# A prologue of its own for the first image's eight groups, with x asked for ahead and two patch tables

## What was changed

`iterate` starts at iteration 8. Ahead of it every engine runs a `prologue` of 10 steps in its own order. In the prologue five places hold x (`xa`, `xb`, `outT` and the two halves of `ygot`), raw rows alternate between `xt` and `x1`, normalized rows between `acc` and `z`, and table stores have a semaphore per parity. The patch table becomes two tensors, each with its four borders zeroed, in place of one whose second half was filled with zeros. The convolution weights are loaded ahead of the last group's table rows, the expert weights behind them, each with a semaphore of its own.

```diff
-    table = nc.dram_tensor("patch_table", (min(images, TABLES) * TH * TW, ENT), F32, kind="Internal").ap()
+    tables = [nc.dram_tensor(f"patch_table{k}", (TH * TW, ENT), F32, kind="Internal").ap() for k in range(TABLES)]
...
+        x_ahead = [xa[:], xb[:], outT[:]] + [
+            ygot[:, k].rearrange("p t c -> p (t c)").rearrange("p (k n) -> p k n", k=CC) for k in range(TOP)]
...
+        def xt_of(a):
+            return x1[:] if a < LAG_B and a % 2 else xt[:]
         def xn_of(a):
-            return acc if a < LAG_B else xt
+            return xt[:] if a >= LAG_B else z[:, 1, :, 0:C] if a % 2 else acc[:]
...
         def iterate(body):
-            for i in range(last):
+            for i in range(LAG_B, last):
                 body(i, active(i))
+        def prologue(first, then, rest):
+            for i in range(LAG_B + 2):
+                first(i, i < LAG_B)
+                then(i - 1, 0 <= i - 1 < LAG_B)
+                rest(i - 3, 0 <= i - 3 < LAG_B - LAG_P)
...
# SyncE
+            def bring_in(a):
+                if a >= AHEAD:
+                    sp.wait_ge(s_a_tok, 2 * (a - AHEAD + 1) if a < LAG_B else 2 * a)
+                sp.dma_start(xa_of(a), xg[a]).then_inc(s_xa[place_of(a)], 16)
+            def keep_table(a):
+                sp.wait_ge(s_a_norm, a + 1)
...
+            def prepare():
+                bring_in(0)
+                sp.dma_start(ident[:], ident_c).then_inc(s_ident, 16)
+                sp.dma_start(inner[:], inner_c).then_inc(s_ident, 16)
+                bring_in(1)
+                sp.wait_ge(s_offw0, 1)
+                for cc in range(CC):
+                    for ky in range(3):
+                        sp.dma_start(offw[:, cc, ky, :, 0:OFF], off_w[:, cc, ky]).then_inc(s_const, 16)
+                bring_in(2)
+                keep_table(0)
+                for dst, src in CONSTS:
+                    sp.dma_start(dst[:], src).then_inc(s_const, 16)
...
+                for a in range(3, LAG_B):
+                    bring_in(a)
+                    keep_table(a - 2)
...
+                keep_table(LAG_B - 2)
+                for k in range(TAPS):
+                    sp.dma_start(convw[:, k], conv_w[:, k]).then_inc(s_convw, 16)
+                sp.wait_ge(s_a_tok, 2 * LAG_B)
+                sp.dma_start(xb[:], xg[0]).then_inc(s_xb, 16)
+                keep_table(LAG_B - 1)
+                for dst, src in WEIGHTS:
+                    sp.dma_start(dst, src).then_inc(s_weights, 16)
...
-                    if images > 1 and on["P"] and not on["X"]:
-                        for n in (0, 1) if i == LAG_P else (i - LAG_P + 1,):
-                            piece = TH * TW // FILLS
-                            rows = table[bass.ds(TH * TW + piece * n, piece), :]
-                            sp.dma_start(rows.rearrange("(x y) e -> x y e", x=TH),
-                                         zeros[0:TH, 0:ENT].unsqueeze(1).broadcast_to([TH, piece // TH, ENT])).then_inc(s_pad, 16)
...
# ScalarE
+            def keep(a, on):
+                if a - 3 >= 0:
+                    squash_mask(a - 3)
+                if 0 <= a - 2 < LAG_B - LAG_P:
+                    shift_columns(a - 2)
+                if on:
+                    keep_rows(a, 0)
+                    keep_rows(a, 1)
...
# VectorE
+            def bring_in(a, on):
+                if a - 4 >= 0:
+                    for _ in take_offsets(a - 4):
+                        pass
+                if on:
+                    channel_stats(a)
+                if a - 4 >= 0:
+                    for part in (place_samples(a - 4), place_weights(a - 4)):
+                        for _ in part:
+                            pass
+                if on:
+                    norm_channels(a)
...
# TensorE
+            def bring_in(a, on):
+                if a - 4 >= 0:
+                    turn_offsets(a - 4)
+                if on:
+                    turn_channels(a, 0)
+                    turn_channels(a, 1)
+            def back(a, on):
+                if on:
+                    turn_back(a, 0)
+                    turn_back(a, 1)
+            def offsets(p, on):
+                if on:
+                    offset_conv(p, 0)
+                    offset_conv(p, 1)
```

More of the change, by code:

```diff
@@ L38 @@
 TABLES = 2
+AHEAD = 5
 CHUNKS = (3, 4, 4, 4, 4, 4, 3, 2, 2, 2)
@@ L231, in build, with place_of, xa_of, uses_of @@
         outT = sb("outT", [PT, CC, GT])
+        x_ahead = [xa[:], xb[:], outT[:]] + [
+            ygot[:, k].rearrange("p t c -> p (t c)").rearrange("p (k n) -> p k n", k=CC) for k in range(TOP)]
+        def place_of(a):
+            return a % AHEAD if a < LAG_B else 0
+        def xa_of(a):
+            return x_ahead[place_of(a)]
+        def uses_of(a):
+            return sum(place_of(k) == place_of(a) for k in range(a + 1))
+        def xt_of(a):
+            return x1[:] if a < LAG_B and a % 2 else xt[:]
         def xn_of(a):
-            return acc if a < LAG_B else xt
+            return xt[:] if a >= LAG_B else z[:, 1, :, 0:C] if a % 2 else acc[:]
+        def stored(a):
+            return 64 * (a // 2 + 1)
         ps_t = [bank(f"ps_t{i}", [PT, 2, CC, PT]) for i in range(2)]
@@ L249, in build @@
         s_pad = sem("s_pad")
-        s_xa = sem("s_xa")
+        s_xa = [sem(f"s_xa{i}") for i in range(AHEAD)]
         s_xb = sem("s_xb")
-        s_tab = sem("s_tab")
+        s_tab = [sem(f"s_tab{i}") for i in range(2)]
         s_out = sem("s_out")
@@ L319, in build @@
         TOPS, RANKED, TABLE = 21, 17, 19
-        WEIGHTS = [(convw[:, k], conv_w[:, k]) for k in range(TAPS)]
-        WEIGHTS += [(w1s[:, e], w1[:, e]) for e in range(E)] + [(w2s[:], w2)]
+        WEIGHTS = [(w1s[:, e], w1[:, e]) for e in range(E)] + [(w2s[:], w2)]
         CONSTS = [(convb, conv_b.partition_broadcast(PT)), (rw, router_w),
@@ new lines, in bring_in @@
+            def bring_in(a):
[4 more added lines that the diff above has]
+                sp.wait_ge(s_a_norm, a + 1)
+                entries = tables[a // GPI % TABLES].rearrange("(y x) e -> y x e", x=TW)
+                for half in range(2):
+                    for r in range(2):
+                        y = a % GPI * ROWS + (r + 1 - half)
+                        dst = entries[bass.ds(y, TILES, 2), 1:HW + 1, half * C:(half + 1) * C]
+                        sp.dma_start(dst.rearrange("t x c -> x t c"),
+                                     xn_of(a)[HW * r:HW * r + HW]).then_inc(s_tab[a % 2], 16)
@@ L446, in body @@
                 for j in range(PAIRS):
-                    if j == 0:
-                        prepare()
+                    if j == 0 and on["A"]:
+                        bring_in(a)
                     if (b := block_at(i, j, STORED)) is not None:
@@ L462, in body @@
                         sp.dma_start(out[o], outT[:]).then_inc(s_out, 16)
+            prepare()
             iterate(body)
             sp.wait_ge(s_out, 16 * groups)
-            sp.wait_ge(s_tab, 64 * groups)
+            sp.wait_ge(s_tab[0], stored(groups - 2))
+            sp.wait_ge(s_tab[1], stored(groups - 1))
             sp.wait_ge(s_pad, 16 * N_PAD)
@@ L541, in body @@
                     return
-                pool.wait_ge(s_tab, 64 * GPI * (g // GPI) + 64 * GPI)
+                for parity in range(2):
+                    pool.wait_ge(s_tab[parity], stored(g // GPI * GPI + GPI - 2 + parity))
                 pool.wait_ge(s_pad, 16 * N_PAD)
@@ L561, in body @@
                         collect((s - 21) // 2)
+            for a in range(LAG_B):
+                rsqrt_channels(a)
             iterate(body)
@@ L567, in _, with take_channels @@
             experts = {}
+            def take_channels(a, q):
+                act.wait_ge(s_a_tok, 2 * a + q + 1)
+                if a < LAG_B:
+                    act.wait_ge(s_a_norm, count(a - 1))
+                else:
+                    act.wait_ge(s_a_norm, a)
+                if a > LAG_B:
+                    act.wait_ge(s_tab[(a - 1) % 2], stored(a - 1))
+                    act.wait_ge(s_a_back, 2 * a)
+                nc.scalar.copy(xt_of(a)[:, 2 * q:2 * q + 2].rearrange("p t c -> p (t c)"),
+                               (ps_conv[q] if a < LAG_B else ps_m)[:]).then_inc(s_a_raw, 1)
@@ new lines, in keep_rows @@
+            def keep_rows(a, q):
+                act.wait_ge(s_a_back, 2 * a + q + 1)
+                if a == 0:
+                    act.wait_ge(s_zero, 2)
+                    act.wait_ge(s_ident, 32)
+                act.wait_ge(s_p_conv, count(a - 1))
+                half = (ps_m[:] if a >= LAG_B else ps_t[q][:].rearrange("p h c t -> p (h c t)")).rearrange(
+                    "p (c r w) -> p c r w", c=CC, w=HW)
+                at, row, edge = ((a - 1) % CRING, CROWS - 1, 0) if q == 0 else ((a + 1) % CRING, 0, 3)
+                nc.scalar.activation(chan[:, :, at, row], half[:, :, edge], ACT.Copy,
+                                     scale=inner[:, q, bass.ds(a, 1)])
```

(174 more changed lines are left out.)

187 lines of the change are left out of this document (49 added, 138 removed).

## The program it belongs to

```python
x = x + _L0_conv_ref(_ln_c(x), L0_conv_weight, L0_conv_bias, L0_conv_p_weight, L0_conv_p_bias)
t = _to_tokens(x)
t = t + _L0_ffn_ref(_ln_t(t), L0_ffn_router_w, L0_ffn_w1, L0_ffn_b1, L0_ffn_w2, L0_ffn_b2)
# _deform_forward, for each of 9 taps
pout = _conv2d(x, p_weight, p_bias)            # 27 channels: offsets dy, dx and a mask
py = base_y + ki + dy; px = base_x + kj + dx
sampled = bilinear(x, py, px) * sigmoid(mask)  # 4 neighbours
out = einsum('bckhw,ock->bohw', sampled, w) + bias
```

## Where the time went without the edit

| | |
|---|---|
| median of 3 runs | 3187.9 us (3187.24 to 3188.69) |
| time of the profiled execution | 3188.84 us |
| its span | 3186.9 us |
| PE busy | 2608.5 us (82%) |
| DVE busy | 2144.5 us (67%) |
| POOL busy | 1927.1 us (60%) |
| DMA | 876.55 MB, mean 275 GB/s |
| mean granted TensorE clock | 0.936 |

### Its profile

One profiled execution on the slowest core, in us unless ns is written; L12 is line 12 of the kernel. 1 busy time (PEld: TensorE's weight loads), 2 busy tenths in 40 slices (PEclk: granted clock), 3 DMA queues, 4 the chain that ended last, 5 costly groups with the idle time before them and its releaser, 6 DMA issues.

```text
span 3186.9 us, 54148 instructions
## 1 busy us (share of the span) xinstructions
PE 2608.5 (82%) x14164; PEld 2103.9 (66%) x14164; DVE 2144.5 (67%) x6795; ACT 1505.2 (47%) x3547; POOL 1927.1 (60%) x1842
## 2 busy tenths in 40 slices
PE   2458787998789897988788897999798889888776
PEld 1237565777577775777677776777677777777662
DVE  1259787777777786777777786777767777775322
ACT  1235444555355554555355554555455455554441
POOL 1047776556776657666766666666766666665314
PEclk8679988999899998999999998999899999999995
DMA  7369887888898888888898888888889888986433
GB/s 219 115 224 343 311 316 277 286 293 291 279 320 292 302 276 309 300 299 290 271 326 288 301 294 304 308 310 299 272 300 314 284 307 294 309 295 209 144 114 117
DMA packets 348341, 876.55 MB, mean 275 GB/s; under 512 B 45888, under 2 KB 162632, under 8 KB 347916
## 3 DMA queue, kind: packets, MB, share of 16 engines
q0 software_dynamic: 193664, 684.44, 62.2%
q1 hardware_dynamic: 154380, 188.67, 17.8%
HBM read 723.90 MB, written 149.04 MB: 274 GB/s over the span
## 4 chain that ended last, share of the span: by engine, by line
PE 56%; DVE 11%; POOL 9%; issue 9%; DMA 7%; ACT 4%; SPq 1%; ACTq 0%; DVEq 0%; POOLq 0%
PE ps_conv L1047 18%; PE ps_y L1087 10%; PE ps_f L1067 9%; DVE samp L735 5%; POOL patch L549 5%; PE ps_t L1023 5%; DMA patch<-patch_table,idx_ring 4%; PE ps_m L1146 4%; POOL z_rows L501 2%; PE ps_n L1195 2%; PE ps_f L1058 2%; ACT zinT L609 2%; DMA xa<-xg 1%; PE ps_n L1131 1%; SPq L427 1%
## 5 line engine op out<-in xcount | busy, mean ns | idle before, releaser
L735 DVE SCALAR_TENSOR_TENSOR samp<-patch,w_ring,samp 128x256 f32<-128x256 f32 x3456 | 1502.9, 477 | 432.3 <-ACT samp L581 429.0
L549 POOL DMA_INDIRECT patch<-patch_table,idx_ring x1152 | 1233.9, 1071 | 763.6 <-DVE samp L735 502.7
L1047 PE MATMUL ps_conv<-convw,sampT 128*128 128x256 f32 x4608 | 1158.9, 395 | 74.9 <-ACT sampT L588 74.7
L1047 PEld LDWEIGHTS ps_conv<-convw,sampT 128*128 128x128 f32 x4608 | 866.9, 199 | 185.4 <-ACT sampT L588 84.3
L581 ACT ACTIVATE samp<-patch,w_ring 128x256 f32<-128x256 f32 x1152 | 542.7, 512 | 351.9 <-DMA patch<-patch_table,idx_ring 335.7
L1087 PE MATMUL ps_y<-w2s,hT 128*128 x1304 | 360.7, 400 | 163.5 <-DVE yout L766 89.0
L588 ACT COPY sampT<-ps_t 128x512 f32<-128x512 f32 x576 | 337.5, 586 | 330.3 <-PE ps_t L1023 328.5
L1067 PE MATMUL ps_f<-zinT,w1e 128*128 128x128 f32 x2400 | 337.5, 285 | 99.6 <-ACT zinT L609 99.6
L1067 PEld LDWEIGHTS ps_f<-zinT,w1e 128*128 128x128 f32 x2400 | 309.0, 194 | 143.9 <-ACT zinT L609 135.3
L1023 PE MATMUL ps_t<-ident,samp 128*128 128x128 f32 x2304 | 361.9, 281 | 44.8 <-DVE samp L735 44.6
L1087 PEld LDWEIGHTS ps_y<-w2s,hT 128*128 128x128 f32 x1304 | 229.6, 193 | 238.3 <-issue 217.2
(11 more groups left out here) (147 smaller groups left out, 2094.2 us busy)
## 6 DMA issues: line engine op xcount, KB each, us to landing
zin<-z_rows SPq DMA_DIRECT2D x326, 136.0 KB
y_rows<-yout SPq DMA_DIRECT2D x326, 128.0 KB
patch_table<-xt SPq DMA_DIRECT2D x96, 256.0 KB
patch<-patch_table,idx_ring POOLq DMA_INDIRECT x1152, 6.3
xa<-xg SPq DMA_DIRECT2D x32, 512.0 KB, 7.9
xb<-xg SPq DMA_DIRECT2D x32, 512.0 KB
out<-outT SPq DMA_DIRECT2D x32, 512.0 KB, 4.9
patch_table<-zeros SPq DMA_DIRECT2D x6, 1430.0 KB
```

Source lines behind the costliest of these rows:

```text
L549: nc.gpsimd.indirect_dma_start(patch[:, n % GRING], None, table, bass.IndirectOffsetOnAxis(idx_ring[:, g % RING, s:s + 1], 0)).then_inc(s_ ...
L735: ins = nc.vector.scalar_tensor_tensor(samp[:, n % SRING], src, w_ring[:, g % RING, c, s:s + 1], samp[:, n % SRING], ALU.mult, ALU.add)
L1047: ins = nc.tensor.matmul(dst, sampT[:, j % TRING, h, cc], convw[:, k, cc], start=False, stop=(k == TAPS - 1 and cc == CC - 1), skip_group_ ...
```

## On the chip

New time over old: 0.972, so faster.

The kernel after takes 3100.3 us, median of 4 runs (3098.65 to 3101.95), beside 3188.3 us for the kernel before in the same session. The ratio is 0.972, 95% interval 0.9706 to 0.9734, so 88 us less. The prediction was 3100 us.

What follows compares the result with a forecast made beforehand. The prediction took the serial group steps before the first gather as the bound: that gather moves from 194 to about 100 us, so 3187.9 - 94 + 6 (expert weights) = 3100 us, range 3078 to 3126.

Steps and rivals of the forecast that it cites:

- The wait for x leaves the chain: Ahead of the first gather: x requested up to five groups ahead takes its request and wait (6.11 us) off each group's chain.
- Two buffers for raw and normalized rows let the groups overlap: Ahead of the first gather: with x asked for ahead and two buffers each, stages of different groups overlap; no separate size.
- A step is 12.4 us, set by TensorE's order and the shifts: Per group before the loop: transposes 2 x 1.97, convolution 5.75, three shifts of about 0.58, some 1 us besides; formerly 24.2.
- The expert weights give back half of 11 to 12 us: First gathers of the loop: 4 MB of weights loading beside them cost 11 to 12 us in full, half counted, 6 us.
- The sum: Whole kernel: 3187.9 us less 94 gained ahead of the first gather, plus 6 given back, makes 3100 us.
- That the prologue was limited by its traffic: Follow-up rival, not in the prediction: traffic is the prologue's main cost; removing it alone saves over 20 us; no chance given.
- The other side: Whole loop: two table tensors make gathers 4% slower, about 120 us, time 3220 us; chance of slower by over 0.2% 0.025.

## Afterwards

### Why the time fell by 88 us, and where the prediction was right and wrong

**The main cause.** Stage B of the loop may gather only when all eight groups of the first image are in the table, so the start of the first gather sets everything behind it. It moved from 194.0 to 92.4 us, since the steps of one group, which ran one after another in 24.2 us, now overlap in 10.5 us. The starts of the first gather split this, each change measured by itself or on top of another:

| kernel | first gather | time against before |
|---|---|---|
| before | 194.0 us | 1 |
| before, zeros and weights out of the prologue | 179.7 us | 0.9987 |
| before, x asked for one group ahead | 148.1 us | 0.9841 |
| before, both | 140.2 us | 0.9859 |
| after, x asked for behind the store | 140.7 us | 0.9869 |
| after, single raw and normalized buffers | 95.9 us | 0.971 |
| after | 92.4 us | 0.972 |

Two changes carry it. The request for x ahead of the table store is worth 46 us alone in the old kernel, and taking it out of the new one costs 48 us. Less traffic on top of it brings the first gather another 7.9 us forward, and nothing in the time. The new order, in which VectorE takes offsets four groups behind and TensorE convolves three behind, with x further ahead, comes with the remaining 48 us (140.2 to 92.4). That part was not taken apart by runs, except that the second buffers are 3.6 us of it; that the order carries the rest is read from the traces. In the trace of the old kernel with both changes no step from its third group on waits for x, so x further ahead has nothing to shorten there. The 48 us lie in two places of the two traces: the third group is normalized at 20.3 us in place of 48.8, since it no longer waits for the first convolution and so for the constants, and the five steps from there take 63 us in place of 83. The row of the kernel after:

```profile
20.29 1.38 DVE L802 TENSOR_SCALAR acc<-xt,mv_a,rs_a 128x256 f32<-128x256 f32 x4 [1.53 <-issue]
```

**"The wait for x leaves the chain": right.** It was 3.1 us of store issues and 5 to 6 us of load in each step, and both came back when x was asked for behind the store again.

**"Two buffers for raw and normalized rows let the groups overlap": wrong as a reason.** With one buffer each the first gather came 3.6 us later and the kernel took 0.971 of the time before, the same as with two (0.972). Of the 3.6 us, 1.1 were left at the sixth group and 0.1 at the last gather. From the fifth group on no normalization of that run waits for a table store (the third and the fourth do), and its four steps from 46.4 us take 10.1 us in the mean: there the one normalized buffer is free again before it is wanted. What overlaps the groups is the order, once x is there.

**"A step is 12.4 us, set by TensorE's order and the shifts": the mechanism right, the size too large.** The four steps measured 10.5 us in the mean. The term that was too large is the two sets of transposes: counted at 2 x 1.97 = 3.94 us, they take 1.8 to 3.4 in the chain; the convolution, counted at 5.75, takes 5.2 to 5.9. The 1.97 us is a time at the lower level of TensorE's clock. In the old kernel TensorE stood idle for 7.4 us, waiting for x, ahead of these transposes, and the granted clock in them was 0.50, that is 1.2 GHz; in the new one, in the step where two sets take 0.88 and 0.91 us, it was 1.00, that is 2.4 GHz. The first row is of the kernel before, the second of the kernel after (window, us, busy us of PE, PEld, DVE, ACT and POOL, granted clock, DMA share, GB/s):

```profile
149.22:151.19 1.97, 1.97 (x9) 1.97 (x10) 0.00 (x0) 0.59 (x1) 0.00 (x0) 0.50 0.84 295
55.20:57.00 1.80, 1.80 (x17) 1.72 (x16) 0.81 (x3) 1.80 (x5) 0.00 (x0) 1.00 0.98 244
```

In the other three of the four steps the granted clock over the transposes was 0.52 to 0.61 and they took 2.8 to 3.4 us. So a part of what the new order saves is clock. The first gather, forecast at 100 us, came at 92.4, 7.6 us earlier: the first groups took 31.9 us where 30 were counted, the five steps 52.9 where 62 were, and the last store with its issue 7.6 where 8 were.

**"The expert weights give back half of 11 to 12 us": the mechanism right, the size too small.** The gain of 101.6 us at the first gather is 94.4 at the second group and 91.6 at the sixth: 10 us, where 11 to 12 us are the full price of 4 MB at 336 to 384 GB/s. Loading the weights one iteration later moved the loss into the second and third group, and the sixth group's gathers started at the same time within 0.3 us. The old kernel with the traffic taken out of its prologue, the expert weights among it, started its first gather 14.3 us earlier and the sixth group's 3.5. The old kernel with only x ahead still loads the weights in its prologue, and its 45.9 us at the first gather were 48.1 at the sixth group; with the weights moved behind the prologue too, 53.8 became 47.9. So the loop's first groups, with the DMA engines at 0.9 and more, paid 8 to 11 us for these bytes, nearly in full, and of the two places tried it did not matter which.

**The sum.** The two size errors nearly cancelled: 7.6 us more gained ahead of the loop, and 13.4 us given back by the last gather where 6 were counted. That the forecast of 3100 us was met within 1 us is luck. The 3.4 us given back between the sixth group and the last gather are no more than what kernels with the same loop there differ by: 1.4 us given back with the expert weights later, 5.2 with x behind the store, 7.2 gained in the old kernel with the traffic alone. Their cause was not sought and stays open.

**What fell besides.** That the prologue was limited by its traffic: with 8.4 MB of zeros gone and the weights moved, the old kernel's first gather came 14.3 us earlier and its time was 0.9987 of before (0.9974 to 1.0001). One step of seven was held up by traffic; the others waited for one another.

**The other side**, slower gathers from two table tensors, did not come: a gather takes 1078 ns on GpSimd beside 1071, and 6.2 us from issue to landing beside 6.3.

### What to carry to other kernels

Where a loop waits for a stage that must be complete, time that stage by the step of one item. Asking for the input ahead and putting a dependent part some items behind in program order can be worth the same, 46 to 48 us each here, while a second buffer is worth only what the chain shows waiting for it, 3.6 us here. A load moved out of a prologue that the DMA engines did not limit, into a loop that kept them at 0.9 or more, was paid for there nearly in full, in either of the two iterations that were tried.

### What the hardware showed beyond this

An issue on SyncE is not of a fixed price. The four table store issues of a group took 0.58 to 1.05 us each when the queue was short (78.36 to 81.54 us in the new kernel with x behind the store). In the old kernel with x ahead, where the weights and zeros had just been asked for at 0.4 to 0.5 us for each weight load, the first of four took 9.63 us and the four 18.8; with weights and zeros taken out of that place the same four took 3.2. A request that is cheap to place so held up the next ones of the same engine.

A gather's landing stretched from 6.22 to 13.34 us where SyncE's queue had the expert weights to load, with the engines' time split about evenly between the two queues (53.9 and 47.9%). With these loads one iteration later, the gathers' queue had 98.3% in the same 14 us, and the gather on the chain landed in 6.72 us.
